# GpSimd normalises by multiply and add with neighbouring scalar columns instead of subtract and multiply

### What does this kernel compute?

```python
def layernorm(x, eps=1e-5):
    m, v = mean(x, -1), var(x, -1)
    return (x - m) / sqrt(v + eps)
h = layernorm(x)
q, k, v = h @ Wq + bq, h @ Wk + bk, h @ Wv + bv   # 16 q heads, 4 k/v heads of 64
q, k = rotary(q), rotary(k)
a = softmax(causal(q @ k.T / 8)) @ v              # k, v repeated 4 times
x = x + layernorm(a @ Wo + bo)                    # x1
# W_real, W_imag: 512 x 512, unfolded from tensor-train factors
h = layernorm(x)
f = concat(h_re @ Wr.T - h_im @ Wi.T + b_re, h_re @ Wi.T + h_im @ Wr.T + b_im)
y = x + layernorm(f)
```

### What does the change do?

The scalars of `xb` and `x1b` were (mean, rstd) from two tensors, with subtract then multiply. They are now (rstd, -mean*rstd) from two neighbouring columns of one tensor, with multiply then add. The second column comes from a new one-column instruction for each (`n1`, `n3`: rstd * mean * -1). `y` now adds a negative shift instead of subtracting a positive one; `m2` forms its first part with a minus sign, and `m4` is two one-column instructions, product and sum, instead of one. The plan's table has entries for `n1` and `n3` and a longer one for `m4`, and all orders are computed anew from it; the entries of `xb`, `x1b` and `y` keep their durations. New semaphores order the new instructions.

```diff
@@ -145,12 +145,14 @@
         "r4": ("POOL", 0, 570, 620, tiles, lambda g: (("ep4", g), old("m4", g - 2), old("x2", g - 2))),
         "bsq": ("POOL", 1, 570, 620, tiles, lambda g: (("bprod", g), old("cb", g - 1))),
         "r1": ("POOL", 3, 570, 620, tiles, lambda g: (("ep1", g), old("xb", g - 2))),
-        "x1b": ("POOL", 1, 1200, 1250, tiles, lambda g: (("r3", g), old("x1d", g - 2))),
+        "n3": ("POOL", 1, 230, 280, tiles, lambda g: (("r3", g), old("x1b", g - 2))),
+        "x1b": ("POOL", 1, 1200, 1250, tiles, lambda g: (("n3", g), old("x1d", g - 2))),
         "rotp": ("POOL", 2, 1590, 1630, thirds,
                  lambda g, nb: (("rot", g, nb), old("ktd", g - 2), old("qtd", g - 2), old("sq", g - 2))),
-        "xb": ("POOL", 3, 1200, 1250, tiles, lambda g: (("r1", g), old("xtd", g - 2))),
+        "n1": ("POOL", 3, 230, 280, tiles, lambda g: (("r1", g), old("xb", g - 2))),
+        "xb": ("POOL", 3, 1200, 1250, tiles, lambda g: (("n1", g), old("xtd", g - 2))),
         "m2": ("POOL", 4, 220, 270, tiles, lambda g: (("r2", g), old("y", g - 2))),
-        "m4": ("POOL", 4, 220, 270, tiles, lambda g: (("r4", g), ("m2", g), old("y", g - 2))),
+        "m4": ("POOL", 4, 540, 600, tiles, lambda g: (("r4", g), ("m2", g), old("y", g - 2))),
         "y": ("POOL", 4, 1120, 1170, tiles, lambda g: (("x2", g), ("m4", g))),
         "sq": ("ACT", 0, 1650, 1750, tiles, lambda g: (("rotp", g, 2), old("kt", g - 2))),
         "ctd": ("SP", 0, 90, DMA_TR, tiles, lambda g: (("norm", g, 3), old("wo", g - 2, 1))),
...
@@ -515,14 +517,14 @@
         mv2 = [sb(f"mv2{k}", [128, 2], F32) for k in range(2)]
         mv3 = [sb(f"mv3{k}", [128, 2], F32) for k in range(2)]
         mv4 = [sb(f"mv4{k}", [128, 2], F32) for k in range(2)]
-        rs1 = [sb(f"rs1{k}", [128, 1], F32) for k in range(2)]
+        rs1 = [sb(f"rs1{k}", [128, 2], F32) for k in range(2)]
         rs2 = [sb(f"rs2{k}", [128, 1], F32) for k in range(2)]
-        rs3 = [sb(f"rs3{k}", [128, 1], F32) for k in range(2)]
+        rs3 = [sb(f"rs3{k}", [128, 2], F32) for k in range(2)]
         rs4 = [sb(f"rs4{k}", [128, 1], F32) for k in range(2)]
         ve = sb("ve", [128, 4], F32)
         power = sb("power", [128, 2], F32)
         bsq = sb("bsq", [128, 1], F32)
-        shift = [sb(f"shift{k}", [128, 2], F32) for k in range(2)]
+        shift = [sb(f"shift{k}", [128, 3], F32) for k in range(2)]
         qkp = [sb(f"qkp{k}", [128, 2], F32) for k in range(2)]
         qkm = sb("qkm", [128, 2], F32)
         krun = sb("krun", [128, 1], F32)
...
@@ -1065,12 +1067,12 @@
                         p.wait_ge(v_fl, 2)
                     p.dma_start(out=wffn[127:128, 7 * 1024:8 * 1024], in_=bffn_t.ap()).then_inc(s_bf, 16)
                 if name == "xb":
-                    if unmet(g_r1, g + 1):
-                        p.wait_ge(g_r1, g + 1)
+                    if unmet(g_n1, g + 1):
+                        p.wait_ge(g_n1, g + 1)
                     if unmet(s_xt[g % 2], 16 * (g // 2)):
                         p.wait_ge(s_xt[g % 2], 16 * (g // 2))
-                    p.tensor_scalar(out=xb[g % 2][:, 0:1023], in0=xf[g % X_BUFS][:, 0:1023], scalar1=mv1[g % 2][:, 0:1],
-                                    scalar2=rs1[g % 2][:], op0=ALU.subtract, op1=ALU.mult).then_inc(g_xb, 1)
+                    p.tensor_scalar(out=xb[g % 2][:, 0:1023], in0=xf[g % X_BUFS][:, 0:1023], scalar1=rs1[g % 2][:, 0:1],
+                                    scalar2=rs1[g % 2][:, 1:2], op0=ALU.mult, op1=ALU.add).then_inc(g_xb, 1)
                 elif name == "rotp":
                     nb = ev[2]
                     q = 3 * g + nb
...
@@ -1100,6 +1102,20 @@
                         p.wait_ge(a_e, u + 1)
                     p.affine_select(out=esb[:, es:es + 512], in_=esb[:, es:es + 512], pattern=[[0, 4], [1, 128]],
                                     compare_op=ALU.is_ge, fill=zero, base=0, channel_multiplier=-1).then_inc(g_mask, 1)
+                elif name == "n1":
+                    if unmet(g_r1, g + 1):
+                        p.wait_ge(g_r1, g + 1)
+                    if unmet(g_xb, g - 1):
+                        p.wait_ge(g_xb, g - 1)
+                    p.tensor_scalar(out=rs1[g % 2][:, 1:2], in0=rs1[g % 2][:, 0:1], scalar1=mv1[g % 2][:, 0:1], scalar2=-1.0,
+                                    op0=ALU.mult, op1=ALU.mult).then_inc(g_n1, 1)
+                elif name == "n3":
+                    if unmet(g_r3, g + 1):
+                        p.wait_ge(g_r3, g + 1)
+                    if unmet(g_x1b, g - 1):
+                        p.wait_ge(g_x1b, g - 1)
+                    p.tensor_scalar(out=rs3[g % 2][:, 1:2], in0=rs3[g % 2][:, 0:1], scalar1=mv3[g % 2][:, 0:1], scalar2=-1.0,
+                                    op0=ALU.mult, op1=ALU.mult).then_inc(g_n3, 1)
                 elif name == "r2":
                     if unmet(v_ep2, g + 1):
                         p.wait_ge(v_ep2, g + 1)
...
@@ -1113,7 +1129,7 @@
                         p.wait_ge(v_ep3, g + 1)
                     if unmet(g_x1b, g - 1):
                         p.wait_ge(g_x1b, g - 1)
-                    p.tensor_tensor(out=rs3[g % 2][:], in0=ve[:, 2:3], in1=power[:, 0:1], op=ALU.pow).then_inc(g_r3, 1)
+                    p.tensor_tensor(out=rs3[g % 2][:, 0:1], in0=ve[:, 2:3], in1=power[:, 0:1], op=ALU.pow).then_inc(g_r3, 1)
                 elif name == "r4":
                     if unmet(v_ep4, g + 1):
                         p.wait_ge(v_ep4, g + 1)
...
@@ -1127,7 +1143,7 @@
                         p.wait_ge(v_ep1, g + 1)
                     if unmet(g_xb, g - 1):
                         p.wait_ge(g_xb, g - 1)
-                    p.tensor_tensor(out=rs1[g % 2][:], in0=ve[:, 0:1], in1=power[:, 0:1], op=ALU.pow).then_inc(g_r1, 1)
+                    p.tensor_tensor(out=rs1[g % 2][:, 0:1], in0=ve[:, 0:1], in1=power[:, 0:1], op=ALU.pow).then_inc(g_r1, 1)
                 elif name == "bsq":
                     if unmet(v_prod, g + 1):
                         p.wait_ge(v_prod, g + 1)
...
@@ -1139,31 +1155,35 @@
                         p.wait_ge(g_r2, g + 1)
                     if unmet(g_n4, g - 1):
                         p.wait_ge(g_n4, g - 1)
-                    p.tensor_tensor(out=shift[g % 2][:, 0:1], in0=mv2[g % 2][:, 0:1], in1=rs2[g % 2][:],
-                                    op=ALU.mult).then_inc(g_n2, 1)
+                    p.tensor_scalar(out=shift[g % 2][:, 0:1], in0=rs2[g % 2][:], scalar1=mv2[g % 2][:, 0:1], scalar2=-1.0,
+                                    op0=ALU.mult, op1=ALU.mult).then_inc(g_n2, 1)
                 elif name == "m4":
                     if unmet(g_r4, g + 1):
                         p.wait_ge(g_r4, g + 1)
+                    if unmet(g_y, g - 1):
+                        p.wait_ge(g_y, g - 1)
+                    p.tensor_scalar(out=shift[g % 2][:, 1:2], in0=rs4[g % 2][:], scalar1=mv4[g % 2][:, 0:1], scalar2=-1.0,
+                                    op0=ALU.mult, op1=ALU.mult).then_inc(g_m4, 1)
+                    if unmet(g_m4, g + 1):
+                        p.wait_ge(g_m4, g + 1)
                     if unmet(g_n2, g + 1):
                         p.wait_ge(g_n2, g + 1)
-                    if unmet(g_y, g - 1):
-                        p.wait_ge(g_y, g - 1)
-                    p.tensor_scalar(out=shift[g % 2][:, 1:2], in0=mv4[g % 2][:, 0:1], scalar1=rs4[g % 2][:],
-                                    scalar2=shift[g % 2][:, 0:1], op0=ALU.mult, op1=ALU.add).then_inc(g_n4, 1)
+                    p.tensor_tensor(out=shift[g % 2][:, 2:3], in0=shift[g % 2][:, 1:2], in1=shift[g % 2][:, 0:1],
+                                    op=ALU.add).then_inc(g_n4, 1)
                 elif name == "y":
                     if unmet(v_x2, g + 1):
                         p.wait_ge(v_x2, g + 1)
                     if unmet(g_n4, g + 1):
                         p.wait_ge(g_n4, g + 1)
-                    p.tensor_scalar(out=x1f[g % X1_BUFS][:], in0=x1f[g % X1_BUFS][:], scalar1=shift[g % 2][:, 1:2], scalar2=1.0,
-                                    op0=ALU.subtract, op1=ALU.mult).then_inc(g_y, 1)
+                    p.tensor_scalar(out=x1f[g % X1_BUFS][:], in0=x1f[g % X1_BUFS][:], scalar1=shift[g % 2][:, 2:3], scalar2=1.0,
+                                    op0=ALU.add, op1=ALU.mult).then_inc(g_y, 1)
                 elif name == "x1b":
-                    if unmet(g_r3, g + 1):
-                        p.wait_ge(g_r3, g + 1)
+                    if unmet(g_n3, g + 1):
+                        p.wait_ge(g_n3, g + 1)
                     if unmet(s_x1t[g % 2], 16 * (g // 2)):
                         p.wait_ge(s_x1t[g % 2], 16 * (g // 2))
-                    p.tensor_scalar(out=x1b[g % 2][:, 0:1023], in0=x1f[g % X1_BUFS][:, 0:1023], scalar1=mv3[g % 2][:, 0:1],
-                                    scalar2=rs3[g % 2][:], op0=ALU.subtract, op1=ALU.mult).then_inc(g_x1b, 1)
```

(6 more changed lines are left out.)

### What does the profiler show before the change?

The page is one execution under the profiler, slowest core; times in us unless marked ns, Lnnn a source line. Parts: engine busy times, 40 slices in busy tenths (PEclk is TensorE's granted clock), DMA queues, the critical chain, the costliest instruction groups (busy, mean ns, idle before and its releaser), DMA issues.

```text
span 1134.9 us, 26915 instructions; the slowest of 8 cores (1129.9 to 1134.9 us)
## 1 busy us (share of the span) xinstructions
PE 897.6 (79%) x9196; PEld 464.1 (41%) x9196; DVE 604.8 (53%) x1344; ACT 630.8 (56%) x681; POOL 732.8 (65%) x657
## 2 busy tenths in 40 slices
PE   1067888978798899986987878787889888898863
PEld 1033444434344444443543434344444444445431
DVE  6145647565564656565646546555645566543441
ACT  1003435657566787776855135564377777778810
POOL 6057677777666777767763968667775678554423
PEclk9978889899877887899987779889886899987875
DMA  9805333233222332323232233332324223111010
GB/s 168 167 16 78 60 67 87 60 87 69 68 66 60 89 67 60 77 68 73 67 53 62 67 79 64 82 66 69 83 54 87 60 66 75 48 48 39 20 38 28
DMA packets 158996, 77.81 MB, mean 69 GB/s; under 512 B 145872, under 2 KB 149104, under 8 KB 158864
## 3 DMA queue, kind: packets, MB, share of 16 engines
q1 hardware_dynamic: 154128, 69.89, 27.9%
q0 software_dynamic: 4736, 6.21, 3.4%
HBM read 29.33 MB, written 16.78 MB: 41 GB/s over the span
## 4 chain that ended last, share of the span: by engine, by line
PE 38%; POOL 20%; issue 16%; DVE 11%; DMA 9%; ACT 5%; POOLq 1%; DVEq 1%; SPq 0%; ACTq 0%
PE dn_ps L644 24%; PE s_ps L702 7%; POOL x1b L1165 6%; PE dn_ps L723 5%; POOL rot L1093 5%; ACT e_s L1029 3%; DMA x1t<-x1b 3%; DMA xf<-x 3%; POOL x1f L1158 2%; DVE st L774 2%; POOL xb L1072 2%; DVE pb L837 2%; POOL e_s L1101 2%; DMA ctxt<-ctxs 1%; DVE pa L835 1%
## 5 line engine op out<-in xcount | busy, mean ns | idle before, releaser
L1029 ACT ACTIVATE e_s<-s_ps,cbias 128x1024 bf16<-128x1024 f32 x544 | 575.7, 1115 | 283.9 <-PE s_ps L702 258.1
L644 PE MATMUL dn_ps<-wqkv_s,xt_s 64*128 64x512 bf16 (+1 forms) x1519 | 328.9, 407 | 59.4 <-DVE wqkv_s L790 47.4
L644 PE MATMUL dn_ps<-wffn_s,x1t 64*128 64x512 bf16 x1023 | 266.7, 450 | 50.5 <-DMA x1t<-x1b 44.3
L702 PE MATMUL s_ps<-qt_s,kt_s 64*128 64x512 bf16 x1088 | 271.6, 434 | 14.9 <-ACT e_s L1029 13.3
L644 PE MATMUL dn_ps<-wo_s,ctxt 64*128 64x512 bf16 x990 | 240.4, 414 | 7.4 <-DMA ctxt<-ctxs 3.6
L723 PE MATMUL dn_ps<-v_s,e_s 128*128 128x65 bf16 x4276 | 183.5, 200 | 49.1 <-POOL e_s L1101 26.1
L723 PEld LDWEIGHTS dn_ps<-v_s,e_s 128*128 128x128 bf16 x4276 | 156.7, 102 | 126.0 <-issue 125.2
L644 PEld LDWEIGHTS dn_ps<-wqkv_s,xt_s 64*128 64x128 bf16 (+1 forms) x1519 | 120.0, 100 | 150.2 <-issue 90.9
L644 PEld LDWEIGHTS dn_ps<-wffn_s,x1t 64*128 64x128 bf16 x1023 | 97.1, 108 | 133.9 <-issue 106.7
L1165 POOL TENSOR_SCALAR x1b<-x1f,mv,rs 128x1023 bf16<-128x1023 f32 x32 | 122.9, 3841 | 6.6 <-POOL rs L1116 6.6
L1072 POOL TENSOR_SCALAR xb<-xf,mv,rs 128x1023 bf16<-128x1023 f32 x32 | 122.2, 3819 | 4.3 <-POOL rs L1130 4.0
(11 more groups left out here) (69 smaller groups left out, 665.4 us busy)
## 6 DMA issues: line engine op xcount, KB each, us to landing
xf<-x SPq DMA_DIRECT2D x32, 512.0 KB, 4.1
y<-x1f SPq DMA_DIRECT2D x32, 512.0 KB, 2.7
wqkv_s<-wqkv POOLq DMA_DIRECT2D x6, 512.0 KB, 21.9
wo_s<-wo POOLq DMA_DIRECT2D x2, 1024.0 KB, 36.1
bob<-bo POOLq DMA_DIRECT2D x1, 512.0 KB, 26.8
xt_s<-xb SPq DMA_TRANSPOSE x32, 3.1
kt_s<-rot SPq DMA_TRANSPOSE x32, 2.3
qt_s<-rot SPq DMA_TRANSPOSE x32, 3.1
```

What stands on the lines that cost most here:

```text
L644: mm = t.matmul(f32_of(job), src[rows, m * 128:(m + 1) * 128], w[rows, m * width + nb * 512:m * width + (nb + 1) * 512], start=start, stop ...
L702: mm = t.matmul(ps[:, o + 512 * b:o + 512 * b + 512], ktv[rows, H, kv_slot(g, blk)], qt[g % QT_BUFS][rows, 4 * H * 128:(4 * H + 4) * 128], ...
L1029: a.activation(out=bass.AP(esb, ea, [[E_WIDTH, 128], [eb - ea, 2], [1, 512]]), in_=bass.AP(ps, o, [[2048, 128], [512, 2], [1, 512]]), func ...
```

### How fast was the old version?

| what | value |
|---|---|
| time, median of 3 | 1136.4 us |
| profiled execution's own time | 1136.46 us |
| span of its slowest core (core 7) | 1134.9 us |
| busy, PE / POOL / ACT / DVE | 897.6 / 732.8 / 630.8 / 604.8 us |
| POOL xb L1072, mean of 32 | 3819 ns |
| POOL shift L1142 (tensor_tensor, one column), mean of 32 | 237 ns |
| PE busy, 200 to 400 us / 800 to 1000 us | 171.72 / 175.16 us |
| 840 to 880 us: PE busy, granted clock | 38.53 us, 0.79 |
| 760 to 800 us: PE busy, granted clock | 32.34 us, 0.96 |
| mean granted clock of core 7 | 0.849 |

### Did it help?

The kernel now needs 13.8% less time.

The kernel after the change takes 979.05 us (median of 4, 976.21 to 984.56) against 1136.83 us before on the same chip; the ratio is 0.8617, 95% interval 0.8578 to 0.8656. That is 158 us less; 1090 us (1060 to 1128) had been forecast.

A forecast was written before the change was run, and what follows sets the result against it. TensorE, the busier engine, was taken to lose idle time behind GpSimd's slow instructions; 1136.4 - 52 (waits) - 6 (last tile) + 16 (clock) = about 1094, a few us more off for the order: 1090 us, range 1060 to 1128.

The forecast's parts named there:

- The length of the fast form: GpSimd's xb, x1b and y: multiply and add at the mask's rate or better takes 1.2 to 1.4 us each.
- Why the old form was slow: GpSimd's normalising instructions, 3.7 to 3.8 us: the subtracting form is slow; multiply and add with neighbouring scalars would be fast.
- GpSimd's relief: GpSimd's busy time: 240 us freed by 96 shorter instructions, less 96 small ones of about 0.24 us, net about 225 us.
- TensorE's waits: TensorE's waits for transposed x1b, mask and squares, 95 us: half to two thirds won, 45 to 60 us.
- The end of the last tile: Last tile's chain, x1b and y in series: 2.5 us each and about 1 us from the shift, 6 us won.
- The clock: TensorE's granted clock: a denser TensorE gets a lower clock and gives back a third, 15 to 18 us.

### Why was the prediction wrong?

The main cause of the 158 us: GpSimd's tensor_scalar instruction takes 3.7 to 3.8 us for 1023 or 1024 columns when its first operation subtracts and 1.1 to 1.2 us when its first operation multiplies or adds. TensorE waits for x1b itself, and for the rotation and the mask that queue behind the three long instructions; it breaks off for them, and behind such breaks its clock is down. With the multiply-and-add forms in the old order of the engines the kernel took 1001.0 us (before on that chip 1139.1); with the subtracting forms in the new order, small instructions included, it took 1170.5 us. The new order is worth 19 us with the fast forms; with the slow ones, it and the 96 small instructions together cost 31 us. With x1b alone subtracting, TensorE's wait for its transpose was 49.0 us instead of 19.2 and the kernel took 1066.7 us; with y alone subtracting, the waits for the squares (of the rotated q and k) and for the mask were 27.4 and 15.4 us instead of 10.0 and 3.7, and it took 1052.5 us.

**The length of the fast form: right, y a little below.** 1.2 to 1.4 us were expected from the mask's rate, 1.21, 1.21 and 1.12 us were measured. The Trainium skill, "GPSIMD Engine Reference", section "4.1 Engine selection", calls GpSimd roughly line-rate for operations of one input; the multiply-and-add rows agree in kind (1117 ns for 1024 columns), the subtracting ones do not (3711 ns), and there the measurement decides.

**Why the old form was slow: partly wrong.** Subtraction was named rightly. With x1b subtracting from neighbouring columns it still took 3842 ns, and with xb multiplying and adding from two tensors 1209 ns, so neighbouring columns are worth nothing. As evidence the prediction took a one-column shift, 792 ns against 237 ns for its neighbour. These means hide two kinds: that shift took 333 to 342 ns in 16 of its 32 executions and 941 to 1418 ns in the 16 at whose start a VectorE instruction with two inputs in SBUF was running or just beginning, a contention that is shown below. It told nothing of the long forms; that subtraction was named rightly rests on the long rows.

**GpSimd's relief: about right.** 225 us net were expected, 208 us measured (732.8 to 524.6). The three long instructions gave 251 us (363.8 to 113.0), a little more than the 240 expected; the small ones took 51 us more than before (33.0 to 84.4), not some 15: two of their five lines averaged 990 and 618 ns, beside VectorE in part of the tiles, though either can take 260 ns.

**TensorE's waits: a little low.** TensorE's waits for x1b's transpose, the mask and the squares were to give 45 to 60 us, of 95; they gave 62 (95.0 to 32.9). All its idle time fell by 84 us between the slowest cores (237.3 to 153.2) and by 90 us on core 5, against 58 us forecast with the end of the last tile.

**The end of the last tile: a little high.** 2.5 us each from x1b and y and 1 us from the shift had been taken, 6 us. The chain from x1b to the end became 4.6 us shorter (28.0 to 23.4). x1b gave its 2.6 us (3.83 to 1.21); the shift gave nothing (1.38 us before, 1.37 and 0.20 us after). That the y of the tile ahead also stood in the chain (3.1 to 1.1 us) had not been counted.

**The clock: wrong in sign, and the step that failed.** The prediction said that a denser TensorE gets a lower clock, and took back 16 us. It read that from two stretches of core 7, one 96% busy at 0.79 and one 81% busy at 0.96. In the first, the low clock made TensorE busy, as the columns show (stretch, length, busy us and matmuls of PE, then PEld, DVE, ACT, POOL, the granted clock, DMA share, GB/s):

```profile
845.00:850.00 5.00, 5.00 (x98) 3.41 (x98) 2.43 (x7) 3.17 (x4) 5.00 (x5) 1.00 0.08 16
...
865.00:870.00 5.00, 5.00 (x25) 1.55 (x24) 2.25 (x6) 3.16 (x4) 2.92 (x3) 0.50 0.27 52
870.00:875.00 5.00, 5.00 (x17) 2.08 (x17) 2.04 (x5) 3.51 (x4) 3.56 (x5) 0.50 0.50 56
```

It is fully busy in all three, at 0.50 with far fewer matmuls (not all of one length). Over the whole kernel the reverse of the forecast is so. On core 5 the clock rose from 0.861 to 0.938, and TensorE's busy time for the same products fell by 68 us (889.5 to 821.1); with 90 us less idle that makes the 159 us of its span (1130.4 to 971.7). The core is chosen because core 7, the slowest before, had some 140 us at a granted clock of 0.81 that core 5 has not. What the kernels of this case did on core 5 (idle is the span less TensorE's busy time):

| kernel | TensorE idle, us | falls to 1.2 GHz | at 1.2 GHz, us |
|---|---|---|---|
| after | 151 | 14 | 120 |
| fast forms, old order | 165 | 15 | 151 |
| after, 384 short instructions added | 171 | 19 | 138 |
| x1b alone subtracting | 199 | 30 | 226 |
| y alone subtracting | 202 | 22 | 178 |
| before | 241 | 39 | 313 |
| subtracting forms, new order | 271 | 41 | 297 |

More idle time goes with a lower clock, but not strictly: how the idle time is cut up counts too, and no run varied that alone. A break shows how: TensorE stood 5.81 us behind a rotation that waited 5.0 us for xb and y; the clock then read 0.53 in the next 5 us, the 1.2 GHz level, and a matmul took 0.63 instead of 0.38 us. The Trainium skill, "TensorE: Matmul & The Clock Gate", part 1, "What's actually happening", has it so: the throttled state is the default, and activity releases it. By that rule, the trace agrees, fewer breaks give a higher clock. How long the clock stays down is open: on core 7, after a wait of 1.47 us that ended at 861.0 us, it stayed at 0.50 from 862.4 to 879.5 us with TensorE busy throughout. From 16 us lost to 68 us won is 84 us, the larger part of the 111 us missed; the rest is idle time.

Is it GpSimd's load or the length of its instructions? With 384 short instructions (239 us in all) added in its idle time, GpSimd was busier than before the change, and the kernel took 1015.0 us. With y alone put back to subtraction, 83 us more, it took 1052.5 us, though no product waits for y. So a microsecond of load cost 0.14 us (33 of 239) in 0.62 us pieces at places of slack, and 0.87 us (72 of 83) in long pieces where the order had expected short ones. These two differ in length and in place at once; how much each does wasn't tried. VectorE was not slowed by the long forms: it was busy for 604.8 us before and 604.5 us after.

### What carries over to other kernels?

On GpSimd write a normalisation as x * rstd + (-mean * rstd), not as a subtraction: the extra one-column instruction costs 0.3 us (265 and 295 ns) and 2.6 us were saved each time. Subtraction as the second operation of a tensor_scalar, and a choice between subtraction and addition in tensor_tensor, weren't tried here. Where an instruction takes three times what the order was computed with, look there first: here it delayed what stood behind it in its engine's queue. When breaks of TensorE go away, count its clock as a gain too: read it over the whole kernel and behind its breaks, and not from the busy share of the same stretch, which a low clock itself raises.

### What did the hardware show that was not expected?

A one-column GpSimd instruction can take as long as a VectorE instruction that started just ahead of it. After the change, 948.5 to 951.5 us (start, us, engine, line):

```profile
949.61 1.28 DVE L928 SCALAR_TENSOR_TENSOR x1f<-x1f,rs,xf 128x1024 f32<-128x1024 f32 x1 [0.86 <-POOL rs L1126]
949.67 1.35 POOL L1158 TENSOR_SCALAR shift<-rs,mv 128x1 f32<-128x1 f32 x1 [0.17 <-POOL rs L1126]
```

The line's durations, shortest, median and longest:

```profile
L1158 POOL TENSOR_SCALAR shift<-rs,mv x32: 260/1348/1352, 124.2 to 949.7; 128x1 f32<-128x1 f32 x32
```

Both are released by the same rstd, so they often meet; GpSimd's ends 0.13 us after VectorE's (951.02 and 950.89). In 22 of the 32 tiles VectorE's instruction was already running when GpSimd's began, and GpSimd's took 1010 to 1352 ns, always until about 0.13 us after VectorE's end. In the other ten it took 260 to 266 ns, also in the two in which VectorE's began 0.07 and 0.24 us after it. The Trainium skill, "SBUF — State Buffer", section "Who interferes with whom", says that a VectorE instruction with two SBUF inputs contends with a GpSimd instruction that reads SBUF; this trace agrees, with 260 ns when GpSimd's comes first and a median of 1348 ns over the line.
